# Edge counts, then edge sums, in a fused graph kernel on one core: leftover banks copied first, copies split over two engines, fewer signals

## The chip, the cores and the metric

The kernel runs on one NeuronCore of a Trainium2 chip. Its engines are TensorE (PE, with its weight loads shown as PEld), VectorE (DVE), ScalarE (ACT), GpSimd (POOL) and SyncE (SP), each with an instruction stream of its own; they meet through semaphores. The metric is the device time of one execution in microseconds (us), given as the median of several.

## What is computed

The reference takes 625 nodes with 256 features and 10,000 edges sorted by their end node, and applies eight residual layers (graph convolutions and expert layers in turn). The change touches only the edge part of the first layer:

```python
x = x + _L0_gnn_ref(_layernorm(x, axis=-1), edge_attr_256, edge_attr_54, edge_attr_18, edge_index, ...)

def _L0_gnn_ref(x, gate_edge, feature1, feature2, edge_index, ...):
    src, dst = (edge_index[0], edge_index[1])
    f1 = feature1 @ w_f1a @ w_f1b * gate_edge
    h1 = jax.ops.segment_sum(x[src] * f1, dst, num_segments=N)
    ...
    f2 = f1 * gate_edge
    h2 = jax.ops.segment_sum(x[src] * f2, dst, num_segments=N)
```

Layers 2 and 3 use the same edges with counts of their own, so the kernel makes the 625 x 625 table of edge counts (how many edges lead from one node to another) once, here, with matmuls.

## The kernel before

Edges are taken in 20 quads of 500 (`NQ`), as four columns of 125 (`TP`). Nodes stand in five tiles of 125 (`NT`). A quad touches one or two node tiles, its windows; the table `m.windows` and packed words tell each engine which (`for_windows`, `word_of`). All of this is in `l0_gnn`, and it has two loops over the quads, one behind the other.

**Counting.** DVE writes one-hot rows of the end nodes in f16 (`onehot16`, L429), ACT and DVE write two "steep" tables each from the start nodes (L367, L435), and PE multiplies them in `tally`: per window and column one matmul into 500 columns of the bank of that node tile (L510) and one into 125 columns (L512), which collect the last node tile's columns in the "rest", banks 5 and 6. PE zeroes seven banks first and closes them afterwards with a zero matmul each (`zero_banks`, L959; the last one signals `counted`). `mark` (L967) is a one-by-one matmul into a corner of bank 7 whose only use is to increment a semaphore behind the matmuls before it; after each quad there is one for DVE (`ohd_free`) and one for ACT (`count_used`). There are four buffers of one-hots and steep tables.

**Hand-over.** ACT waits for `counted` and copies banks 0 to 4 and then the two leftover banks out (L379, L380, L382). PE waits for all of these copies (`countT`, 7), zeroes banks 0 to 4 and goes on to the sums.

**Sums.** Per quad: `features` is four matmuls of 54 rows (two in the array's lower rows, two in the upper) into banks 5 and 6 (L533), each one with an increment of `f1_made`, and a mark `feat_used` that lets SP reload the features. DVE multiplies their result by the gate rows (L461, semaphores `fg0` and `fg1`), by the gathered node rows (L466) and by the gate again (L473), and makes the one-hot rows in f32 (L451). `sums` multiplies one-hots and products into banks 0 to 4 (L542), four f32 matmuls of 512 columns per window, with a mark `msg_used` behind them. PE runs `features(q + 1)` ahead of `sums(q)`. DVE's code for this is a hardware loop of two turns over ten quads (`TURN`), PE's is written out. Gates lie in a ring of five (`GATES`), node rows, gathered by POOL (L343), in a ring of ten.

Ahead of all that PE transposes the normalised nodes (L192) and ACT copies them out (`norm_scalar`, L198 and L200), between its second and third steep table. PE's first zero matmul waits for that. `st.credit` gives a semaphore its first increments with no-ops.

## Time and profile before

| what | value |
|---|---|
| median of 3 runs | 957.35 us (957.33 to 964.75) |
| the profiled execution | 958.06 us |
| its span, first to last instruction | 956.1 us |
| mean granted clock of TensorE | 0.807 |
| PE busy | 735.4 us (77%) |
| DVE, POOL, ACT busy | 424.7, 272.6, 196.5 us |

The profile is of one execution; its times are from the start of the span. A busy time is the union of an engine's instructions. The granted clock is 1.00 at 2.4 GHz and 0.50 at 1.2 GHz. In a timeline, equal instructions in a row are merged into one line with their count, the length is that of the whole row, and the brackets hold the idle time of the engine before it. A row of stretches gives, in this order: from and to, length, busy time and count of PE, PEld, DVE, ACT and POOL, the granted clock, the share of the DMA engines and their GB/s. "issue" names time in which the engine waited for nothing that the profile shows.

### The profile page before, as it was taken

Reading aid. Unit: us, or ns where it says so; the run is one execution under the profiler, and the core shown is the slowest. Engines: PE = TensorE matmul, PEld = TensorE weight load, DVE = VectorE, ACT = ScalarE, POOL = GpSimd, SP = SyncE. Lnnn points to the kernel's source line nnn. Section 1 sums busy time; section 2 is a strip of 40 time slices with the busy share of each in tenths; the row PEclk is TensorE's granted clock in tenths of the full one; section 3 lists DMA queues with packets and bytes.
Section 4 is the critical chain, followed back from the end, with each engine's and each line's share of the span. In section 5 each row is a group of like instructions: output and inputs, shape, how many; then the busy total and the mean of one; then the engine's idle time right before and its main releaser. Section 6 shows DMA issues by size and latency. Waiting matters only on the chain. (4 is left out here: it accounts for less than half of the span.)

```text
span 956.1 us, 11849 instructions
## 1 busy us (share of the span) xinstructions
PE 735.4 (77%) x3172; PEld 513.4 (54%) x3173; DVE 424.7 (44%) x1192; ACT 196.5 (21%) x425; POOL 272.6 (29%) x245
## 2 busy tenths in 40 slices
PE   3979989998279386599589999594469970959976
PEld 1544434476257386466467777452458750634354
DVE  5838867553587655323312222414431115643510
ACT  4740000032121000166123333100022210110120
POOL 3788882000100487887040000101021215010000
PEclk8988999989579555599869999667569995976958
DMA  5979996099048233333022120100559952020001
GB/s 117 182 232 181 187 185 121 2 152 169 3 126 173 52 86 85 86 81 80 9 74 65 57 66 0 30 0 2 170 163 304 304 167 54 23 69 0 1 0 28
DMA packets 68705, 92.86 MB, mean 97 GB/s; under 512 B 23998, under 2 KB 53829, under 8 KB 67697
## 3 DMA queue, kind: packets, MB, share of 16 engines
q1 hardware_dynamic: 41710, 58.39, 25.7%
q0 software_dynamic: 22912, 26.42, 11.9%
q10 hardware_dynamic: 4026, 7.36, 2.4%
q8 instruction: 26, 0.43, 0.2%
q14 instruction: 31, 0.25, 0.1%
HBM read 83.71 MB, written 8.26 MB: 96 GB/s over the span
## 5 line engine op out<-in xcount | busy, mean ns | idle before, releaser
L1021 POOL DMA_INDIRECT l1g_G<-l_nodes,srci x80 | 103.0, 1288 | 30.5 <-issue 24.1
L542 PE MATMUL ps<-l0e_msg,l0e_oh 125*125 125x512 f32 x192 | 90.0, 616 | 2.0 <-DVE l0e_msg L473 1.9
L1175 PE MATMUL ps<-l1g_wg,er_flat 125*125 125x257 f32 x192 | 49.7, 406 | 10.7 <-ACT l1g_wg L1040 7.8
L542 PEld LDWEIGHTS ps<-l0e_msg,l0e_oh 125*125 125x125 f32 x192 | 35.3, 192 | 40.8 <-issue 40.3
L1295 DVE SCALAR_TENSOR_TENSOR l1f_acc<-ps,l1f_gate,l1f_acc 125x256 f32<-125x256 f32 x40 | 19.4, 484 | 84.2 <-PE ps L1269 84.2
L1284 ACT ACTIVATE l1f_h<-ps,l1f_coefs 128x313 f32<-128x313 f32 (+1 forms) x64 | 39.2, 613 | 56.5 <-PE ps L1273 56.5
L192 PE MATMUL ps<-ident,xn 125*128 125x125 f32 x70 | 14.6, 381 | 42.5 <-DVE xn L176 42.3
L1175 PEld LDWEIGHTS ps<-l1g_wg,er_flat 125*125 125x125 f32 x192 | 36.0, 196 | 17.4 <-issue 11.9
L343 POOL DMA_INDIRECT mask_s<-l_nodes,srci x32 | 41.2, 1287 | 9.7 <-issue 9.7
L1709 POOL DMA_INDIRECT l2f_xb<-l_nodes,l2f_who_i x18 | 17.2, 954 | 87.8 <-PE ps L1901 58.3
L1163 PE MATMUL ps<-l1g_at,ident 80*125 80x125 f32 x160 | 34.8, 420 | 5.2 <-DVE l1g_tick L1109 4.7
L1912 PE MATMUL ps<-l2f_xT,l2f_w 128*128 128x128 f32 x272 | 35.6, 287 | 4.0 <-issue 2.3
L1912 PEld LDWEIGHTS ps<-l2f_xT,l2f_w 128*128 128x128 f32 x272 | 33.8, 200 | 8.0 <-issue 7.5
L1163 PEld LDWEIGHTS ps<-l1g_at,ident 80*125 80x125 f32 x160 | 33.9, 331 | 6.1 <-DVE l1g_tick L1109 5.3
L192 PEld LDWEIGHTS ps<-ident,xn 125*128 125x128 f32 x70 | 11.8, 197 | 46.4 <-DVE xn L176 44.7
L1273 PE MATMUL ps<-xnT,l1f_w 128*128 128x312 f32 (+1 forms) x128 | 36.2, 442 | 0.6 <-DVE l1f_score L1398 0.6
L343 POOL DMA_INDIRECT er_flat<-l_nodes,srci x24 | 32.1, 1340 | 14.2 <-issue 14.2
L1269 PE MATMUL ps<-l1f_w,l1f_h 128*125 128x256 f32 x160 | 35.2, 379 | 0.0
L1922 PE MATMUL ps<-l2f_w,l2f_hT 128*128 128x256 f32 x136 | 33.6, 390 | 1.7 <-ACT l2f_hT L1750 0.8
L1273 PE MATMUL ps<-l1f_h,l1f_w 128*128 128x312 f32 (+1 forms) x128 | 34.3, 426 | 0.0
L1040 ACT ACTIVATE l1g_wg<-l1g_G,l1g_w 125x256 f32<-125x256 f32 x80 | 33.8, 493 | 0.1
L343 POOL DMA_INDIRECT count<-l_nodes,srci x24 | 31.3, 1302 | 7.3 <-issue 7.3
(491 smaller groups left out, 1397.4 us busy)
## 6 DMA issues: line engine op xcount, KB each, us to landing
l2f_w<-in_l2f_w SPq DMA_DIRECT2D x34, 512.0 KB, 5.2
er_flat<-in_edge_attr SPq DMA_DIRECT2D x20, 480.0 KB
l1f_w<-in_l1f_w SPq DMA_DIRECT2D x24, 256.0 KB
er_flat<-in_edge_attr SPq DMA_DIRECT2D x4, 1200.0 KB
er_flat<-end_rows SPq DMA_DIRECT2D x2, 2343.8 KB
l_results<-l2f_empty SPq DMA_DIRECT2D x1, 3328.0 KB
mask_s<-end_rows SPq DMA_DIRECT2D x1, 2343.8 KB
l_results<-l2f_yb ACTq DMA_DIRECT2D x17, 128.0 KB, 4.8
```

Source lines behind the costliest of these rows:

```text
L192: nc.tensor.transpose(out, m.xn[:, t, k * P:(k + 1) * P], m.ident[0:TP, 0:TP]).then_inc(st.sem("xn_turned"), 1)
L343: pool.indirect_dma_start(out=xg[b][:, u, :], out_offset=None, in_=table, in_offset=bass.IndirectOffsetOnAxis(ap=m.srci[:, 4 * q + u:4 * q ...
L542: nc.tensor.matmul(m.ps[0:TP, bass.ds(tile, 1), :].rearrange("p b c -> p (b c)"), oh[b][:, u, k * TP:(k + 1) * TP], msg[b][:, u, :, :].rea ...
L1021: pool.indirect_dma_start(out=G[:, e, :], out_offset=None, in_=table, in_offset=bass.IndirectOffsetOnAxis(ap=m.srci[:, e:e + 1], axis=0),) ...
L1040: ins = nc.scalar.activation(wg[h][:, u, 0:C], G[:, 4 * q + u, :], ACT.Copy, scale=w[:, 4 * q + u:4 * q + u + 1])
L1163: ins = nc.tensor.matmul(arow[c % 3][:, u // 4, u % 4 * TP:(u % 4 + 1) * TP], m.ident[0:ET, e:e + 1].to_broadcast([ET, TP]), at[:, :], sta ...
L1175: nc.tensor.matmul(m.ps[0:TP, bass.ds(tile, 1), 0:C + 1].rearrange("p b c -> p (b c)"), oh[:, h, u, k * TP:(k + 1) * TP], wg[h][:, u, :], ...
L1269: ins = nc.tensor.matmul(m.ps[0:TP, k % 8, 0:C], src[:, j, part * TP:(part + 1) * TP], w[:, j, :], start=j == 0, stop=j == kin - 1)
L1273: ins = nc.tensor.matmul(m.ps[:, k % 8, 0:b - a], w[:, j, c * P:(c + 1) * P], src[:, j, a:b], start=j == 0, stop=j == kin - 1)
L1284: nc.scalar.activation(hT[layer][e][:, c, a:b], m.ps[:, k % 8, 0:b - a], ACT.Relu, bias=bias, scale=scale)\
L1912: ins = nc.tensor.matmul(m.ps[:, 2 + c // 2 * 2 + h, (c % 2) * P:(c % 2 + 1) * P], w1[h][:, (k * 4 + c) * P:(k * 4 + c + 1) * P], xT[h][:, ...
L1922: ins = nc.tensor.matmul(m.ps[:, 6 + h, 0:C], hT[h][:, c, :], w2[h][:, c * C:(c + 1) * C], start=c == 0, stop=c == 3)
```

## The change

It does the following in the first layer's edge part.

- PE zeroes the banks in four steps, between its other waits, no longer all seven behind the last wait; ACT copies the transposed nodes before its first steep table.
- In counting, one mark a quad is left, and ACT waits for it too.
- After counting, PE closes banks 5 and 6 first and signals `rest_counted`; ACT copies them; then PE closes banks 0 to 4 and signals `counted`. ACT copies banks 0 to 2 and DVE banks 3 and 4.
- PE makes the features of quad 0 after `rest_out`, and zeroes banks 0 to 4 behind them, after `countT`. The credits of `fg0` and `fg1` come before DVE waits for `counted`.
- `features` increments `f1_made` twice, not four times, and has no mark; SP waits for `f1_made` to reload the features.

```diff
--- before.py
+++ after.py
@@ -310,7 +310,7 @@
                 sp.dma_start(wn[:, :, :], A["wn"].rearrange("p (k n) -> p k n", k=KC)).then_inc(s("attn_w"), 16)
                 with sp.Fori(0, NQ // GATES) as i:
                     for h in range(GATES):
-                        sp.wait_ge(s(f"feat_used{h}"), i + 1)
+                        sp.wait_ge(s("f1_made"), i * 2 * GATES + (2 * h + 2))
                         quad = A["featT"][:, bass.ds(i * GATES * 500 + h * 500, 500)]
                         quad = quad.rearrange("k (v u p) -> k u v p", v=2, u=2)
                         for u, (k0, k1) in enumerate(FEET):
@@ -362,24 +362,23 @@
 
                 def steepen(q):
                     if q >= 4:
-                        act.wait_ge(s(f"count_used{q % 4}"), q // 4)
+                        act.wait_ge(s(f"ohd_free{q % 4}"), q // 4 + 1)
                     for u in range(2):
                         ins = nc.scalar.activation(steep[q % 4][:, u, :], m.iota16[0:TP, 0:N], ACT.Relu,
                                                    bias=past[:, 4 * q + u:4 * q + u + 1])
                     ins.then_inc(s(f"steep{q % 4}"), 1)
 
-                for q in range(2):
-                    steepen(q)
                 norm_scalar(nc, m, act, st, bank=4)
-                for q in range(2, NQ):
+                for q in range(NQ):
                     steepen(q)
                 act.dma_start(m.rows[:, :], A["rows"][None, :].to_broadcast([P, NROW])).then_inc(s("rows_in"), 16)
+                act.wait_ge(s("rest_counted"), 1)
+                nc.scalar.activation(countT[:, 0:4, 4 * TP:N], m.ps[0:TP, 5, :].rearrange("p (t n) -> p t n", t=4)[:, :, 0:TP],
+                                     ACT.Copy).then_inc(s("rest_out"), 1)
+                nc.scalar.activation(countT[:, 4, 4 * TP:N], m.ps[0:TP, 6, 0:TP], ACT.Copy).then_inc(s("rest_out"), 1)
                 act.wait_ge(s("counted"), 1)
-                for t in range(NT):
+                for t in range(3):
                     nc.scalar.activation(countT[:, t, 0:4 * TP], m.ps[0:TP, t, 0:4 * TP], ACT.Copy).then_inc(s("countT"), 1)
-                nc.scalar.activation(countT[:, 0:4, 4 * TP:N], m.ps[0:TP, 5, :].rearrange("p (t n) -> p t n", t=4)[:, :, 0:TP],
-                                     ACT.Copy).then_inc(s("countT"), 1)
-                nc.scalar.activation(countT[:, 4, 4 * TP:N], m.ps[0:TP, 6, 0:TP], ACT.Copy).then_inc(s("countT"), 1)
                 act.dma_start(W[:, :], A["w_l0g"]).then_inc(s("w"), 16)
 
                 act.wait_ge(s("agg_made"), 1)
@@ -437,8 +436,10 @@
                         for_windows(dve, word, h % 2, m.windows, i * 4 + h, onehot16)
                         nc.vector.memset(tick[:, h:h + 1], 0.0).then_inc(s(f"ohd{h}"), 1)
 
+                st.credit(dve, "fg0", "fg1")
                 dve.wait_ge(s("counted"), 1)
-                st.credit(dve, "fg0", "fg1")
+                for t in range(3, NT):
+                    nc.vector.tensor_copy(countT[:, t, 0:4 * TP], m.ps[0:TP, t, 0:4 * TP]).then_inc(s("countT"), 1)
                 with dve.Fori(0, NQ // TURN) as i:
                     for h in range(TURN):
                         b, use = h % 2, i * (TURN // 2) + h // 2
@@ -457,7 +458,7 @@
                         for v in range(2):
                             if v == 0:
                                 dve.wait_ge(s(f"gate{r}"), turn * 32 + 32)
-                                dve.wait_ge(s("f1_made"), i * 4 * TURN + (4 * h + 4))
+                                dve.wait_ge(s("f1_made"), i * 2 * TURN + (2 * h + 2 + 2 * GATES))
                             nc.vector.tensor_tensor(fg[v][:, :, :], m.ps[0:TP, 5:7, v * C:(v + 1) * C],
                                                     gate[r][:, 2 * v:2 * v + 2, :], ALU.mult).then_inc(s(f"fg{v}"), 1)
                         dve.wait_ge(s(f"xg{h}"), (i + 1) * 64)
@@ -476,7 +477,7 @@
 
             @block.tensor
             def _(pe):
-                st.credit(pe, "msg_used0", "msg_used1", *[f"feat_used{h}" for h in range(GATES)])
+                st.credit(pe, "msg_used0", "msg_used1", *["f1_made"] * (2 * GATES))
                 pe.wait_ge(s("per_group"), 1)
                 nc.tensor.matmul(m.ps[0:1, 2, 0:NQ * NT], m.ones[0:TP, 0:1], per_quad[:, :, :].rearrange("p q t -> p (q t)"),
                                  start=True, stop=True).then_inc(s("groups"), 1)
@@ -495,10 +496,12 @@
                 norm_tensor(nc, m, pe, st, bank=4)
                 pe.wait_ge(s("vrow"), 3)
                 pe.wait_ge(s("wf"), 2)
+                zero_banks(nc, m, 2, 512, start=True)
+                zero_banks(nc, m, 4, 512, start=True, first=3)
                 pe.wait_ge(s("xnT_done"), XNT)
+                zero_banks(nc, m, 7, 512, start=True, first=4)
                 pe.wait_ge(s("tables"), 1)
-
-                zero_banks(nc, m, 7, 512, start=True)
+                zero_banks(nc, m, 3, 512, start=True, first=2)
                 with pe.Fori(0, NQ // 4) as i:
                     for h in range(4):
                         if h % 2 == 0:
@@ -517,10 +520,8 @@
                         pe.wait_ge(s(f"steepv{h}"), i * 2 + 2)
                         for_windows(pe, word, h % 2, m.windows, i * 4 + h, tally)
                         mark(nc, m).then_inc(s(f"ohd_free{h}"), 1)
-                        mark(nc, m).then_inc(s(f"count_used{h}"), 1)
-                zero_banks(nc, m, 7, 512, start=False).then_inc(s("counted"), 1)
-                pe.wait_ge(s("countT"), NT + 2)
-                zero_banks(nc, m, NT, 512, start=True)
+                zero_banks(nc, m, 7, 512, start=False, first=5).then_inc(s("rest_counted"), 1)
+                zero_banks(nc, m, NT, 512, start=False).then_inc(s("counted"), 1)
 
                 def features(q):
 
@@ -530,9 +531,10 @@
                         pe.wait_ge(s(f"fg{v}"), q + 1)
                     for v in range(2):
                         for u, (k0, k1) in enumerate(FEET):
-                            nc.tensor.matmul(m.ps[0:TP, 5 + u, v * C:(v + 1) * C], feat[r][k0:k1, v, :], wf[k0:k1, :],
-                                             start=True, stop=True).then_inc(s("f1_made"), 1)
-                    mark(nc, m).then_inc(s(f"feat_used{r}"), 1)
+                            ins = nc.tensor.matmul(m.ps[0:TP, 5 + u, v * C:(v + 1) * C], feat[r][k0:k1, v, :], wf[k0:k1, :],
+                                                   start=True, stop=True)
+                            if v:
+                                ins.then_inc(s("f1_made"), 1)
 
                 def sums(word, q):
                     b = q % 2
@@ -548,7 +550,10 @@
                     for_windows(pe, word, b, m.windows, q, window)
                     mark(nc, m).then_inc(s(f"msg_used{b}"), 1)
 
+                pe.wait_ge(s("rest_out"), 2)
                 features(0)
+                pe.wait_ge(s("countT"), NT)
+                zero_banks(nc, m, NT, 512, start=True)
                 for q in range(NQ):
                     if q % 2 == 0:
                         word = word_of(pe, m.words, q // 2)
@@ -953,9 +958,9 @@
     window(0)
 
 
-def zero_banks(nc, m, banks, width, start):
-
-    for b in range(banks):
+def zero_banks(nc, m, banks, width, start, first=0):
+
+    for b in range(first, banks):
         ins = nc.tensor.matmul(m.ps[0:TP, b, 0:width], m.zeros[:, 0:TP], m.zeros[:, 0:width], start=start, stop=not start,
                                skip_group_check=True)
     return ins
```

## Rows read from the trace of the kernel before

**Rows 1.** Stretches of the span: busy time and count per engine, PE clock, DMA.
```profile
20.80:27.50 6.70, 6.64 (x22) 3.49 (x23) 6.00 (x17) 3.60 (x6) 5.48 (x5) 0.50 0.97 208
27.50:60.50 33.00, 29.93 (x220) 19.62 (x218) 24.16 (x67) 22.59 (x31) 26.61 (x22) 1.00 0.80 182
...
65.10:78.70 13.60, 11.41 (x29) 5.68 (x30) 7.89 (x13) 0.38 (x2) 11.16 (x9) 0.50 1.01 240
78.70:188.60 109.90, 106.73 (x369) 48.22 (x367) 80.31 (x130) 0.00 (x0) 57.50 (x44) 1.00 0.72 137
```

**Rows 2.** Timeline of the start of counting: start us, length us, instruction, idle before.
```profile
16.30 2.94 ACT L367 ACTIVATE l0e_oh<-iota,l0e_past 125x625 f16<-125x625 f16 x4 [1.49 <-issue]
...
19.26 1.07 ACT L198 ACTIVATE xnT<-ps 128x500 f32<-128x500 f32 x2
...
20.86 3.21 PE L959 MATMUL ps<-zeros 1*125 1x512 bf16 x7 [5.12 <-ACT xnT L200]
...
22.74 0.06 DVE L438 MEMSET l0e_tick<- 1x1 f32 x1
...
24.00 0.68 PE L510 MATMUL ps<-l0e_oh,l0e_msg 125*125 125x500 f16 x1
```

**Rows 3.** Timeline: the marks behind a counted quad, and the next weight load.
```profile
28.14 0.08 PEld L967 LDWEIGHTS ps<-zeros 1*1 1x1 bf16 x2 [0.22 <-issue]
...
28.26 0.13 PEld L510 LDWEIGHTS ps<-l0e_oh,l0g_agg 125*125 125x125 f16 x1
```

**Rows 4.** Timeline of the hand-over from counting to sums.
```profile
60.57 1.72 PE L959 MATMUL ps<-zeros 1*125 1x512 bf16 x7
...
62.33 0.59 ACT L379 ACTIVATE l0g_countT<-ps 125x500 f32<-125x500 f32 x1 [6.41 <-PE ps L959]
...
63.76 0.68 DVE L451 TENSOR_TENSOR l0e_oh<-iota,dst 125x500 f32 x1 [7.57 <-issue]
...
64.68 0.63 ACT L380 ACTIVATE l0g_countT<-ps 125x500 f32<-125x500 f32 x1
65.15 0.33 ACT L382 ACTIVATE l0g_countT<-ps 125x125 f32<-125x125 f32 x1
...
65.53 2.39 PE L959 MATMUL ps<-zeros 1*125 1x512 bf16 x5 [3.24 <-ACT l0g_countT L382]
...
67.85 2.07 PE L533 MATMUL ps<-l0g_wf,l0e_feat 54*125 54x256 f32 x8
...
70.00 1.29 DVE L461 TENSOR_TENSOR er_flat<-ps,er_flat 125x512 f32<-125x512 f32 x2 [5.56 <-PE ps L533]
...
73.93 6.05 PE L542 MATMUL ps<-l0e_msg,l0e_oh 125*125 125x512 f32 x8 [0.34 <-DVE l0e_msg L473]
```

**Rows 5.** Timeline of one quad in the steady part of the sums.
```profile
107.89 1.13 PE L533 MATMUL ps<-l0g_wf,mask_s 54*125 54x256 f32 x8
...
108.95 0.07 PEld L967 LDWEIGHTS ps<-zeros 1*1 1x1 bf16 x1 [0.33 <-issue]
...
109.04 3.70 PE L542 MATMUL ps<-l0e_msg,l0e_oh 125*125 125x512 f32 x8
...
111.50 1.29 DVE L473 TENSOR_TENSOR l0e_msg<-l0e_msg,er_flat 125x512 f32<-125x512 f32 x2
...
113.91 3.70 PE L542 MATMUL ps<-l0e_msg,l0e_oh 125*125 125x512 f32 x8
```

**Rows 6.** Groups by line: a VectorE copy out of PSUM (mean ns of one second).
```profile
L679 DVE COPY count<-ps 125x500 f32<-125x500 f32 x2 | 1.4, 680 | 8.7 <-PE ps L603 8.7
```

**Rows 7.** Timeline at the turn of VectorE's loop of ten quads.
```profile
125.84 0.16 PE L967 MATMUL ps<-zeros 1*1 1x1 bf16 x1
...
130.36 0.68 DVE L451 TENSOR_TENSOR l0e_oh<-iota,dst 125x500 f32 x1 [7.64 <-issue]
...
132.39 1.13 PE L533 MATMUL ps<-l0g_wf,l0e_feat 54*125 54x256 f32 x8 [1.52 <-DVE er_flat L461]
...
134.89 3.69 PE L542 MATMUL ps<-l0e_msg,l0e_oh 125*125 125x512 f32 x8 [1.28 <-DVE l0e_msg L473]
```

## The prediction

> **What bounds the kernel now.** I read the table of stretches first [rows 1]. Edge counting runs to 60.5 us with TensorE (PE) busy 29.93 of its last 33.00 us, and edge sums run from 74 to 188.6 us with PE busy 106.73 of 109.90 us. VectorE (DVE) is busy 24.16 and 80.31 us there, so PE sets the pace of both. Between them lies a hand-over, and from 65.1 to 78.7 us the granted clock of PE is 0.50 (1.2 GHz) instead of 1.00 (2.4 GHz). The change works on this hand-over, on the start of counting, and on single marks. All of it stands before 189 us. What follows starts behind the barrier that ends the block and should move as a whole.
>
> Next, the timeline of the hand-over [rows 4]. Call T = 60.57 us the moment at which PE starts the seven closing zero matmuls. ScalarE (ACT) gets "counted" 1.76 us later (62.33), copies five banks and then the two leftovers, and its last copy starts at 65.15 us and lasts 0.33. PE sits idle 3.24 us until 65.53, then zeroes five banks at the low clock (2.39 us) and only then makes the features of quad 0 (67.85, 2.07 us). DVE has its one-hot columns at 63.76, but its first product waits for the features until 70.00. The product's two halves take 1.29 us, PE's second features wait for them, and its sums of quad 0 start at 73.93 and take 6.05 us. The same eight matmuls take 3.70 us at full clock [rows 5].
>
> **The hand-over, step by step.** After the change the leftovers (banks 5 and 6) close first. Two zero matmuls at full clock are part of the 7-fold row: of its 1.72 us I estimate 0.2 as the tail of the last one, so 0.22 each, 0.43 for two, 0.63 with the tail. ACT starts its two leftover copies at about T+0.7. The row of the first lasts until the next starts 0.47 us later (64.68 to 65.15), then 0.33 [rows 4], so they end at T+1.5. PE is busy with the other five banks until T+1.7 anyway, so this signal is no wait: features of quad 0 start at T+1.7 and end at T+2.8 (1.13 us at full clock [rows 5]). They need nothing more: the credits of fg are now given before DVE waits, and features of quad 0 were loaded long ago. Next, "counted" comes at T+1.76 as now. ACT copies three banks at a spacing of 0.47 (62.33 to 64.68 for five [rows 4]), the last 0.59 long: done at T+3.3. DVE copies two. Its nearest row is a copy of the same shape out of the same memory, 680 ns [rows 6]: done at T+3.1, or T+3.6 if they did not overlap at all. So the copies end at T+3.3. PE zeroes five banks until T+4.6, no longer on DVE's way: queued behind PE's new wait for countT are features of quad 1, which wait longer for DVE. On DVE the two copies stand ahead of the loop; the 1.43 us between counted and its first one-hot (62.33 to 63.76) was sequencer work, which runs while the copies do. So the one-hot stays at T+3.2 and ends at T+3.9 (0.68 long). The first product then starts at T+4.0. Before it stood at T+9.43 (70.00). **Gain 5.4 us.** Bounds: if nothing overlaps, the two copies add 1.36 us (gain 4.1); if the one-hot moves no later and the copies are fully hidden, 5.5.
>
> **The clock.** The low stretch followed 3.24 us of idle PE [rows 1, 4]. After the change PE's idle pieces are 0.6 us (before the zeroing), 0.8 us (until features of quad 1, at T+5.4) and 1.4 us (until the sums of quad 0, at T+8.0). A similar set of idle pieces stands at the turn of DVE's loop, 1.52 us and 1.28 us with features between [rows 7], and there the granted clock stayed 1.00 [rows 1]. So I take full clock: sums of quad 0 take 3.70 instead of 6.05 us. **Gain 2.3 us.** If the clock falls again, this term is 0, and the next features cost 0.9 more (2.07 against 1.13 us); the nearest rows give 0 to 2.3, since the fall may also last less than before.
>
> **The start of counting.** Now ACT makes four steep tables first, turns xn at 19.26, and PE waits 5.12 us for it, then zeroes seven banks from 20.86 to 24.07 at the low clock; its first counting matmul is at 24.00 [rows 2]. DVE had the first one-hots ready at 22.80. With ACT's three copies first (from 16.30, 1.07 us for two of them, so done by about 17.8) the zeroing ends before 20 us and PE starts at about 22.85, 1.15 us earlier. The steep tables of quad 0 come at about 19.3 instead of 17.8, still ahead of 22.8. But the clock rises at 27.5 [rows 1]. If it rises at the same time, 1.15 us at half rate are worth 0.6. If the rise moves along, 1.15. If it comes as long after PE's start as now (20.86 to 27.5 is 6.6 us), it comes at 29.5, and 2.0 us more at half rate cost 1.0: a loss of 0.4. I take **0.6**, the middle, with -0.4 and 1.15 as ends. The count itself stays bound by PE; DVE's lead on it grows smaller by no more than this.
>
> **Marks.** In counting two marks follow each quad, and the next weight load comes 0.12 us after the first (28.14 to 28.26 [rows 3]); after a single mark it comes 0.09 us later (108.95 to 109.04 [rows 5]). So the second costs 0.03: 20 quads, **0.6 us**; ends 0 and 20 x 0.09 = 1.8. ACT's steep tables now wait for the other mark, which ended 0.03 later: nothing. In the sums the mark behind the features goes. Its load starts 0.33 us after the last feature load has ended, and the sums' load 0.09 after it [rows 5]. I take 0.09 per quad and not the 0.33, since these match the time that PE needs to finish: the mark's load at 108.95 stands near the end of the features (107.89 + 1.13 = 109.02), and the sums would wait for that too. Of 20 quads the first is counted above and two stand in DVE's turn, where PE waits for DVE: 17 x 0.09 = **1.5 us**. Ends: 0, and 17 x 0.2 = 3.4, if the sums' load could also run under the tail of the last features (0.2 us, as for the zero matmuls above). DVE doesn't take over: it ends a quad's products at 111.50 + 1.29 = 112.79, PE needs them at 113.91 [rows 5]. SyncE's reload of features now waits for f1_made, which comes 0.1 us earlier, and the gates' loads queue behind it: no loss. PE's program starts with five more no-ops for the credits, long before anything waits for it.
>
> The Trainium skill, "TensorEngine Tiling (Array Packing)", Key Properties, says that a change of tiling mode drains TensorE; features use 54 of 64 rows in two halves and the sums 125 rows, so by that rule the drain stays and the mark is worth 0.09 per quad; without a drain it would be 0.2 and the sum below 1.9 us larger. The trace agrees where it can: the first counting matmul, of 125 rows, stands at 24.00, the end of the one-row zeroing (20.86 + 3.21 = 24.07), though its one-hots were ready at 22.80 [rows 2].
>
> **Sum.** 5.4 + 2.3 + 0.6 + 0.6 + 1.5 = 10.4 us. The profiled execution takes 958.06 us (span 956.1 and 1.96 around it), which gives 947.7. The median of the runs shown, 957.35, is 0.71 lower: **947.0 us**. A change of 1% (9.6 us) is about what I call measurable here, so the forecast is just beyond it.
>
> **Rivals.**
> 1. *The clock falls again in the hand-over.* For: from T+2.8 to T+8.0 PE has 2.8 us of idle in 5.2 us, more than in the turn. Against: no single piece is near 3.24 us. Price: 1.7 us (the sums of quad 0 half at the low clock) to 3.2 (all of it and one set of features). Gain about 8.2: 949.2 us.
> 2. *Counting starts earlier but in the slow part.* The zeroing that used to run just before counting (3.21 us) is gone, so the clock rises later; gain there -0.4 instead of 0.6, in all 9.4: 948.0 us.
> 3. *The increments cost by themselves.* If every signal taken from the matmuls saved time: features lose two increments and a mark's. That they serialise would show as products starting late after the last feature; but the first product starts 0.08 us after the features end (67.85 + 2.07 to 70.00 [rows 4]). At most 0.05 of this can go, x 20 = 1.0 more: 946.0 us. The Trainium skill, "TensorE: Matmul & The Clock Gate", The cost: per-tile semaphore tail, gives about 26 ns per increment, and two of them in 20 quads would be the same 1.0 us, as an estimate.
> 4. *DVE's code comes late (slower).* At its loop's turn DVE is silent 7.64 us until 130.36 though its buffer came free at 125.84, and PE then waits 1.52 + 1.28 = 2.8 us [rows 7]. Now DVE idles through the hand-over (6 us), so a late piece of code at the loop's first pass would be hidden. After the change that cover is gone, and the body starts two instructions later. Each such silence on the path costs 4.5 us (from 125.84) to 7.6; at 7.6, two of them make the change slower: 947.0 + 15.2 = 962.2 us. Against: the first pass shows no gap besides its waits.
> 5. *The turn of DVE's loop moves.* The same silence, 2.8 us more or less for PE: 944.2 or 949.8 us.
>
> **Chances.** Forecast 0.55, rival 1 0.22, rival 2 0.10, rival 3 0.05, rival 4 0.03, rival 5 0.05. The span's mean granted clock is 0.807, so PE runs at the low clock in stages behind 189 us too, and such a stretch can come out a little longer or shorter when all moves by 10 us; I count on up to 2 us either way from that. Unknown terms alone reach from 10.4 - 1.3 - 1.0 - 0.6 - 1.5 = 6.0 (951.3) to 10.4 + 0.1 + 0.55 + 1.2 + 1.9 = 14.15 (943.2), and rivals 1 to 3 and 5 end inside. I take these bounds, which leaves out about 1 in 10 and some of the later stages' spread. The range is 943.2 to 951.5. Faster by over 1% is anything under 947.8: two thirds of the forecast's case, rival 3 and some of the rest, 0.50. Within 1%: 0.46. Slower: 0.04.
>
> **What would show it.** In the new trace: the first counting matmul near 22.9 us; the closing zeros near 59.4; one mark a quad there; features of quad 0 two microseconds behind T and at full clock; DVE's first product at T+4.0; sums of quad 0 at T+8.0 and 3.7 us long; a quad of one window every 4.78 us where it was 4.87 (109.04 to 113.91); the last sums 10 us earlier. I am wrong if the first product stands behind T+5.5, if the clock row shows a low stretch there, or if quads keep their 4.87 us.

## The result and the profile after

| what | value |
|---|---|
| before, same chip, 20 runs | 959.28 us (951.83 to 965.22) |
| after, 20 runs | 953.71 us (947.93 to 960.16) |
| ratio after to before | 0.9948, 95% interval 0.9922 to 0.9973 |
| profiled execution of after | 956.28 us, span 954.3 us, granted clock 0.808 |

The change makes the kernel faster by 5.0 us (2.6 to 7.5), half of the 10.4 us of the forecast, and the 953.7 us lie above the range that was given (943.2 to 951.5). Single executions of either kernel spread over 12 to 13 us, and the median of three that stood for the kernel before was 1.9 us too low.

First, the hand-over. The timeline of after, where T = 59.40 us is the start of the closing zeros; it answers to [rows 4], where T was 60.57:

```profile
59.40 1.72 PE L964 MATMUL ps<-zeros 1*125 1x512 bf16 x7
...
60.08 0.59 ACT L376 ACTIVATE l0g_countT<-ps 125x500 f32<-125x500 f32 x1 [5.28 <-PE ps L964]
...
61.05 1.13 PE L534 MATMUL ps<-l0g_wf,l0e_feat 54*125 54x256 f32 x8
61.16 0.59 ACT L381 ACTIVATE l0g_countT<-ps 125x500 f32<-125x500 f32 x1 [0.33 <-PE ps L964]
61.16 1.26 DVE L442 COPY l0g_countT<-ps 125x500 f32<-125x500 f32 x2 [6.51 <-PE ps L964]
...
62.40 0.68 DVE L452 TENSOR_TENSOR l0e_oh<-iota,dst 125x500 f32 x1
...
62.76 1.29 PE L964 MATMUL ps<-zeros 1*125 1x512 bf16 x5 [0.57 <-ACT l0g_countT L381]
62.99 1.28 DVE L462 TENSOR_TENSOR er_flat<-ps,er_flat 125x512 f32<-125x512 f32 x2
...
64.42 1.61 PE L534 MATMUL ps<-l0g_wf,l0e_feat 54*125 54x256 f32 x8 [0.38 <-DVE er_flat L462]
...
66.92 6.08 PE L544 MATMUL ps<-l0e_msg,l0e_oh 125*125 125x512 f32 x8 [0.88 <-DVE l0e_msg L474]
```

The rest banks are copied from T+0.7, the features of quad 0 run at T+1.65 and at full clock, the two copying engines work side by side, and DVE's first product starts at T+3.59 (forecast T+4.0, in before T+9.43). The sums of quad 0 start at T+7.52 (forecast T+8.0, in before T+13.37). But they last 6.08 us and not 3.70. The stretches of after say why (columns as in [rows 1]):

```profile
19.30:27.30 8.00, 5.22 (x20) 3.07 (x21) 6.04 (x18) 4.83 (x8) 6.50 (x5) 0.50 0.99 196
27.40:59.30 31.90, 28.49 (x193) 18.82 (x191) 23.21 (x67) 21.66 (x30) 25.52 (x21) 1.00 0.84 182
62.00:64.90 2.90, 1.95 (x11) 1.09 (x11) 2.90 (x6) 0.70 (x2) 2.29 (x3) 1.00 1.12 270
65.00:71.70 6.70, 5.82 (x12) 2.47 (x9) 5.91 (x10) 0.00 (x0) 5.48 (x5) 0.50 1.00 306
...
126.40:133.20 6.80, 5.37 (x8) 2.16 (x7) 6.16 (x11) 0.00 (x0) 5.58 (x5) 0.50 0.89 194
...
183.40:954.30 770.90, 573.52 (x2508) 432.76 (x2506) 294.98 (x912) 159.71 (x368) 162.87 (x152) 0.78 0.32 83
```

From 19.3 to 27.3 us the clock is 0.50, then 1.00 up to the hand-over. It is 0.50 again from 65 to 71.7 us: the low stretch is half as long as before (6.8 against 13.6 us) but lies over the sums of quad 0. There is a second one from 126.4 us, at the turn of DVE's loop, where the first trace had none. The timeline there, against [rows 7]:

```profile
123.28 0.16 PE L972 MATMUL ps<-zeros 1*1 1x1 bf16 x1
...
123.37 0.68 DVE L452 TENSOR_TENSOR l0e_oh<-iota,dst 125x500 f32 x1 [7.93 <-issue]
...
125.39 1.15 PE L534 MATMUL ps<-l0g_wf,l0e_feat 54*125 54x256 f32 x8 [1.95 <-DVE er_flat L462]
...
127.97 6.28 PE L544 MATMUL ps<-l0e_msg,l0e_oh 125*125 125x512 f32 x8 [1.43 <-DVE l0e_msg L474]
```

The start of counting, against [rows 2]. PE zeroes in pieces beside its other work and no longer just ahead of counting; its first counting matmul, which waits for DVE, comes 1.92 us earlier (22.08 against 24.00). Of that 1.06 us is the start of the whole program, which wanders by up to 1.4 us from trace to trace (DVE writes the first table words, which the counting loops wait for, at 17.22 us here and at 18.28 in before).

```profile
14.60 0.86 PE L964 MATMUL ps<-zeros 1*125 1x512 bf16 x3
...
16.65 1.51 PE L964 MATMUL ps<-zeros 1*125 1x512 bf16 x4 [1.19 <-ACT xnT L200]
...
22.08 0.67 PE L513 MATMUL ps<-l0e_oh,l0e_msg 125*125 125x500 f16 x1 [3.92 <-DVE l0e_tick L437]
```

The steady part of the sums, against [rows 5]. These are PE's rows:

```profile
74.08 3.70 PE L544 MATMUL ps<-l0e_msg,l0e_oh 125*125 125x512 f32 x8
...
77.80 1.13 PE L534 MATMUL ps<-l0g_wf,mask_s 54*125 54x256 f32 x8
...
78.86 3.70 PE L544 MATMUL ps<-l0e_msg,l0e_oh 125*125 125x512 f32 x8
...
84.00 7.13 PE L544 MATMUL ps<-l0e_msg,l0e_oh 125*125 125x512 f32 x16 [0.29 <-DVE l0e_msg L474]
```

A quad of one window takes 4.78 us (74.08 to 78.86), as forecast. The next takes 5.14: its sums wait for DVE, which made two one-hots for the two windows that follow. In the trace of before the same two quads took 4.87 and 4.97.

### The profile page after: what moved, and what is told of

Same layout as the page of the kernel before. It is cut to its first block and busy times, and to the rows that moved or that the text cites. A ratio compares the mean times of both kernels' runs of the same rounds, so it can differ in the third digit from the quotient of the medians.

```text
span 954.3 us, 11794 instructions
## 1 busy us (share of the span) xinstructions
PE 733.4 (77%) x3132; PEld 512.3 (54%) x3133; DVE 425.8 (45%) x1194; ACT 195.4 (20%) x423; POOL 270.8 (28%) x245
## 3 DMA queue, kind: packets, MB, share of 16 engines
q0 software_dynamic: 22912, 26.42, 11.7%
## 5 line engine op out<-in xcount | busy, mean ns | idle before, releaser
L544 PE MATMUL ps<-l0e_msg,l0e_oh 125*125 125x512 f32 x192 | 92.6, 631 | 3.4 <-DVE l0e_msg L474 3.0
L192 PE MATMUL ps<-ident,xn 125*128 125x125 f32 x70 | 14.6, 384 | 42.3 <-DVE xn L176 42.3
```

Of the source, the lines that this page charges most:

```text
L192: nc.tensor.transpose(out, m.xn[:, t, k * P:(k + 1) * P], m.ident[0:TP, 0:TP]).then_inc(st.sem("xn_turned"), 1)
L544: nc.tensor.matmul(m.ps[0:TP, bass.ds(tile, 1), :].rearrange("p b c -> p (b c)"), oh[b][:, u, k * TP:(k + 1) * TP], msg[b][:, u, :, :].rea ...
```

## The experiments

All were taken on one core; each ratio is to the kernel before on the same chip. It isn't the quotient of the two medians (for e1 that would be 0.9916, not 0.9942), and gains in us are worked out from the ratio. The table sorts the traces by stage. All columns are microseconds and come from timelines like those above: from the moment at which DVE writes the first table words to the closing zeros (T), from T to the sums of quad 0, from there to the features of quad 2 (this holds the clock term), from sums to sums of quads 9 to 11 (the turn), from the features of quad 2 to the start of the last matmul of the sums, and all behind that, where every kernel has the same code.

| trace | counting | T to sums 0 | sums 0 | turn | rest of sums | behind them |
|---|---|---|---|---|---|---|
| before | 42.3 | 13.37 | 6.07 | 12.7 | 108.0 | 768.1 |
| e9 before again | 44.2 | 13.36 | 6.37 | 15.5 | 110.8 | 774.4 |
| e2 start alone | 44.5 | 13.36 | 6.24 | 15.7 | 111.0 | 774.1 |
| e3 marks alone | 42.7 | 13.36 | 6.77 | 16.5 | 111.2 | 774.1 |
| e1 hand-over alone | 42.4 | 7.76 | 4.67 | 14.8 | 110.1 | 766.4 |
| after | 42.2 | 7.52 | 6.10 | 15.7 | 110.3 | 770.9 |
| e4 after again | 42.1 | 7.52 | 5.89 | 15.2 | 109.9 | 765.6 |
| e5 fillers at start | 42.7 | 7.52 | 6.28 | 15.4 | 109.9 | 774.8 |
| e6 fillers, hand-over | 42.2 | 7.73 | 3.62 | 15.2 | 109.6 | 767.9 |
| e7 fillers at turn | 43.2 | 7.72 | 5.92 | 13.5 | 108.0 | 766.1 |
| e10 one engine | 42.0 | 8.64 | 4.89 | 12.6 | 107.2 | 769.4 |
| e8 no turn | 42.2 | 7.80 | 5.85 | 9.7 | 104.4 | 764.3 |
| e11 no turn, fillers | 42.4 | 10.86 | 3.62 | 9.7 | 104.2 | 774.0 |
| e12 the same, and start | 42.1 | 7.73 | 3.61 | 9.7 | 104.2 | 777.3 |

**e1_hand: the hand-over alone.** Counting, its marks and the sums' signals as before.

```diff
-                zero_banks(nc, m, 7, 512, start=False).then_inc(s("counted"), 1)
-                pe.wait_ge(s("countT"), NT + 2)
-                zero_banks(nc, m, NT, 512, start=True)
+                zero_banks(nc, m, 7, 512, start=False, first=5).then_inc(s("rest_counted"), 1)
+                zero_banks(nc, m, NT, 512, start=False).then_inc(s("counted"), 1)
...
+                pe.wait_ge(s("rest_out"), 2)
                 features(0)
+                pe.wait_ge(s("countT"), NT)
+                zero_banks(nc, m, NT, 512, start=True)
```

> The kernel before with the hand-over alone changed (leftover banks closed and copied first, copies over two engines, features of quad 0 ahead of the zeroing). In the one trace of the changed kernel VectorE's first product stands 3.6 us behind the closing zeros and was at 9.4 before, and the clock fell all the same, from 64.9 to 71.8 us. Theory A (the hand-over gives its whole 5.8 us and the clock gives nothing, since the gaps that are left in it still let it fall): first product at T+3.6, sums of quad 0 at T+7.5 and 6.0 us long, time 5 to 6.5 us below the kernel before. Theory B (the gain of the hand-over is mostly given back in the sums, above all at the turn of VectorE's loop): same T+3.6, but the sums as a whole get 2 us or more longer and the time is only 2 to 4 us below. Theory C (my forecast): sums of quad 0 are 3.7 us long and the gain is 7.7 us.

Measured: 952.66 us against 960.74, ratio 0.9942 (0.9909 to 0.9975), 5.6 us faster (2.4 to 8.7). In the trace the product stands at T+3.59 as in after. All of the gain that could be measured in whole times is in this part.

**e2_start: the start of counting alone.**

```diff
-                for q in range(2):
-                    steepen(q)
                 norm_scalar(nc, m, act, st, bank=4)
-                for q in range(2, NQ):
+                for q in range(NQ):
...
+                zero_banks(nc, m, 2, 512, start=True)
+                zero_banks(nc, m, 4, 512, start=True, first=3)
                 pe.wait_ge(s("xnT_done"), XNT)
+                zero_banks(nc, m, 7, 512, start=True, first=4)
                 pe.wait_ge(s("tables"), 1)
-                zero_banks(nc, m, 7, 512, start=True)
+                zero_banks(nc, m, 3, 512, start=True, first=2)
```

> The kernel before with only the start of counting changed (transposed nodes copied first, banks zeroed between other waits). Theory A (the zero matmuls that ran just before counting are gone, so PE starts earlier but spends longer at the low clock): first counting matmul some 0.9 to 1.1 us earlier relative to VectorE's table words, stretch of counting at 0.50 longer by about as much or more, end of counting 0 to 0.6 us earlier, time within 1 us of the kernel before. My forecast: 0.6 us faster, with -0.4 to 1.15 as ends.

Measured: 960.19 us, ratio 1.0026 (0.9988 to 1.0064): no gain. PE starts 0.86 us earlier after the table words (4.86 us against 5.72), and then stops. In the timeline of e2, "issue" ends the idle time, so no semaphore that the profile shows holds PE:

```profile
27.66 0.42 PE L510 MATMUL ps<-l0e_oh,l0g_agg 125*125 125x500 f16 x1
...
30.21 0.21 PE L512 MATMUL ps<-l0e_oh,l0g_agg 125*125 125x125 f16 x1 [2.13 <-issue]
```

**e3_marks: the marks and increments alone.**

```diff
                         mark(nc, m).then_inc(s(f"ohd_free{h}"), 1)
-                        mark(nc, m).then_inc(s(f"count_used{h}"), 1)
...
-                                             start=True, stop=True).then_inc(s("f1_made"), 1)
-                    mark(nc, m).then_inc(s(f"feat_used{r}"), 1)
+                            if v:
+                                ins.then_inc(s("f1_made"), 1)
```

> The kernel before with only the signals changed (one mark a quad in counting, none of its own for the features). Theory A: 4.78 us per quad of one window instead of 4.87, 0.02 to 0.03 less per counted quad, together 1.5 to 2.1 us faster. Rival: VectorE has become late in the quads with two windows and at its turn, so that part of it is lost and the sums are only 0.5 to 1.2 us shorter.

Measured: 961.58 us, ratio 1.0004 (0.9962 to 1.0045). The interval would hold a gain of 3.6 us, so the forecast's 2.1 can't be excluded from this run; the stages decide (below).

**e4_after: the whole change again,** unchanged code, beside the three parts.

> The changed kernel once more, for a second trace and for times beside the same runs of the kernel before. If the single parts add up: e1 + e2 + e3. If the clock decides: in this trace the low stretches around the hand-over and the turn of VectorE's loop stand elsewhere or are missing, and the sums are 113.3 us long (66.9 to 180.3 in the first trace) only if the clock falls at the turn, else about 110.9.

Measured: 951.55 us, ratio 0.992 (0.9887 to 0.9954), 7.7 us faster. With the first comparison that makes two intervals, 2.6 to 7.5 and 4.4 to 10.9 us.

**e5 to e7: keep the clock up.** A filler is a matmul of old numbers into bank 7, which nobody reads: it computes nothing that is used. Each kernel is after with fillers where PE idles: ahead of counting (e5), in the hand-over (e6), at the turn (e7).

```diff
+def fill(nc, m, count):
+    for _ in range(count):
+        nc.tensor.matmul(m.ps[0:TP, 7, 0:500], m.iota16[0:TP, 0:TP], m.iota16[0:TP, 0:500], start=True, stop=True,
+                         skip_group_check=True)
# e5: fill 5 and 2 ahead of two waits, 16 behind the last zeroing before counting
# e6:
                 features(0)
+                fill(nc, m, 2)
                 pe.wait_ge(s("countT"), NT)
                 zero_banks(nc, m, NT, 512, start=True)
+                fill(nc, m, 3)
...
+                    if q == 0:
+                        fill(nc, m, 6)
# e7: the same, for q == TURN: 7 ahead of features(q + 1) and 5 behind them
```

> The changed kernel with 23 filler matmuls (125 rows, 500 columns, f16, into an unused part of bank 7) in PE's idle time ahead of counting. They compute nothing that is used. If the low clock is what eats the earlier start of counting: granted clock 1.00 through the first quads, their starts 1.3 us apart instead of 2.4, counting (37.3 us from its first matmul to the closing zeros in the traces of the changed kernel) 1.5 to 2.5 us shorter, time 1.5 to 2.5 us less. Rival: PE is held by VectorE's tables or by its own instruction stream there, and counting gets shorter by less than 0.7 us.

Measured: 951.39 us, ratio 0.9881 (0.984 to 0.9922). The first two quads run at full clock, 1.3 us apart instead of 2.4. Then PE stops, as in e2, and the count ends 42.7 us after the words instead of 42.2. Its timeline, PE only:

```profile
26.04 0.22 PE L518 MATMUL ps<-l0e_oh,l0g_agg 125*125 125x125 f16 x1
28.14 0.16 PE L982 MATMUL ps<-zeros 1*1 1x1 bf16 x1 [1.89 <-issue]
```

The stop seems to be a wait for code: the DMA queue q8, of kind "instruction", has one 16 KB packet here, from 25.11 to 26.48 us, and PE goes on 1.7 us after it has landed. This is that queue (packets, MB, share of the DMA engines) in the stretch from 25.0 to 26.5 us:

```profile
q8 instruction: 1, 0.02, 5.7%
```

Behind the stop the clock is low as well:

```profile
28.20:31.50 3.30, 3.04 (x12) 2.01 (x13) 3.23 (x10) 1.52 (x2) 2.69 (x3) 0.50 1.10 177
```

So the lower ratio isn't from counting; on 6 runs its interval overlaps that of e4.

> The changed kernel with 11 filler matmuls in the idle pieces of the hand-over (2, 3 and 6). They compute nothing that is used. If the clock term of the forecast failed only because those pieces still let the clock fall: clock 1.00 from 62 to 75 us, sums of quad 0 3.7 us long instead of 6.1, time 2.0 to 2.4 us less than the changed kernel. If the fall has another cause, the sums of quad 0 stay at 5 to 6 us.

Measured: 954.6 us, ratio 0.9923 (0.9883 to 0.9963). In the trace the clock stays at 1.00 and the sums of quad 0 are short:

```profile
62.66 0.64 PE L976 MATMUL ps<-iota 125*125 125x500 f16 x2
63.30 1.29 PE L968 MATMUL ps<-zeros 1*125 1x512 bf16 x5
64.52 0.85 PE L976 MATMUL ps<-iota 125*125 125x500 f16 x3
65.30 1.13 PE L534 MATMUL ps<-l0g_wf,l0e_feat 54*125 54x256 f32 x8
66.36 1.48 PE L976 MATMUL ps<-iota 125*125 125x500 f16 x6
67.67 3.60 PE L544 MATMUL ps<-l0e_msg,l0e_oh 125*125 125x512 f32 x8
```

The column "sums 0" goes from 6.10 and 5.89 to 3.62 us: full clock there is worth the 2.3 us of the forecast, but after the change it doesn't come by itself. In the whole time 2.3 us don't show beside the spread.

> The changed kernel with 12 filler matmuls (7 and 5) in PE's two idle pieces at the turn of VectorE's loop. They compute nothing that is used. If the fall of the clock there (seen in the traces of e1 to e4 and of the changed kernel, not in that of the kernel before) costs 2.3 to 2.5 us: quad 10's sums 4.9 us to the next instead of 7.4, time 2 us less than the changed kernel. Rival: fillers that come late stand ahead of the features of quad 11 and cost as much as they save, within 1 us.

Measured: 951.23 us, ratio 0.989 (0.9845 to 0.9936). The silence of DVE is as long (7.67 us), the clock stays up, and the turn takes 13.5 us instead of 15.2 to 15.7:

```profile
124.44 0.68 DVE L452 TENSOR_TENSOR l0e_oh<-iota,dst 125x500 f32 x1 [7.67 <-issue]
124.45 1.69 PE L976 MATMUL ps<-iota 125*125 125x500 f16 x7
...
128.96 3.69 PE L544 MATMUL ps<-l0e_msg,l0e_oh 125*125 125x512 f32 x8 [0.17 <-issue]
```

**e8_no_turn: after, with DVE's loop written out.**

```diff
-                with dve.Fori(0, NQ // TURN) as i:
+                for i in range(NQ // TURN):
```

> The changed kernel with VectorE's loop of two turns over ten quads written out as twenty quads. If the silence at the turn (7.2 to 8.9 us in six traces) is its jump back and the fetch of its code: no silence, no idle PE there, sums of quads 9 to 11 start 9.9 us apart instead of 15.2 to 15.7, time 4 to 6 us less than the changed kernel. If VectorE is late there for another reason (a buffer, a gate load), the two idle pieces of PE stay and the time is within 1 us. If written-out code costs more fetches, new silences stand elsewhere.

Measured: 945.18 us, ratio 0.9856 (0.9807 to 0.9905): the lowest ratio of all, 14 us (9 to 19) under the kernel before. On 6 runs its interval just overlaps that of e4; the stages show the gain without the spread, 9.7 us at the turn instead of 15.2 to 15.7. The silence is gone. Where DVE idled 7.93 us up to the one-hot of the turn, it idles 3.48 and waits for a buffer, and then 0.18; PE's sums follow each other at 4.78 us:

```profile
118.44 0.68 DVE L452 TENSOR_TENSOR l0e_oh<-iota,dst 125x500 f32<-125x500 f16 x1 [3.48 <-PE ps L972]
119.21 3.70 PE L544 MATMUL ps<-l0e_msg,l0e_oh 125*125 125x512 f32 x8
...
123.31 0.68 DVE L452 TENSOR_TENSOR l0e_oh<-iota,dst 125x500 f32<-125x500 f16 x1 [0.18 <-issue]
123.99 3.70 PE L544 MATMUL ps<-l0e_msg,l0e_oh 125*125 125x512 f32 x8
```

**e9_before: the kernel before, once more:** was the full clock at the turn of [rows 7] the rule?

> The kernel before once more, for a second trace. If its first trace was a lucky draw at the turn of VectorE's loop: the clock falls there, sums of quads 9 to 11 start 15 us apart or more instead of 12.7, and the sums after quad 0 take some 110.5 to 111 us instead of 108.0. If the changed kernel made the turn worse: again 12.7 and 108.0.

Measured: span 966.1 us, clock 0.799. The turn of this second trace of the same code:

```profile
131.50 0.68 DVE L451 TENSOR_TENSOR l0e_oh<-iota,dst 125x500 f32 x1 [7.85 <-issue]
...
133.53 1.13 PE L533 MATMUL ps<-l0g_wf,l0e_feat 54*125 54x256 f32 x8 [1.74 <-DVE er_flat L461]
...
136.03 6.34 PE L542 MATMUL ps<-l0e_msg,l0e_oh 125*125 125x512 f32 x8 [1.28 <-DVE l0e_msg L473]
```

The same waits as in [rows 7], and sums of 6.34 us instead of 3.69. The low clock at the turn belongs to the kernel before as well; its first trace was the lucky one. The hand-over has a surprise too: the clock fell at 62.88 us (T+1.68), as the 3.24 us of idle time began and not behind them. PE had been busy for 5.54 of the 5.60 us ahead of it:

```profile
57.20:62.80 5.60, 5.54 (x37) 3.33 (x36) 0.00 (x0) 0.00 (x0) 4.66 (x4) 1.00 0.93 328
```

**e10_one_engine: after, with ACT copying all five banks.**

```diff
-                for t in range(3):
+                for t in range(NT):
...
-                for t in range(3, NT):
-                    nc.vector.tensor_copy(countT[:, t, 0:4 * TP], m.ps[0:TP, t, 0:4 * TP]).then_inc(s("countT"), 1)
```

> The changed kernel with ScalarE copying all five banks, VectorE none. Five copies at 0.47 us end 0.9 us later than three, so PE zeroes its banks later (T+4.3 to T+5.6) and reaches the features of quad 1 at about the time at which VectorE has made room for them (T+5.0). VectorE's first product stays at T+3.6 or comes some 0.1 earlier. If the split matters only through the zeroing: sums of quad 0 at most 0.7 us later, time within 0.7 us of the changed kernel. Rival: the split is a large part of the hand-over's gain (over 1.5 us).

Measured: 954.59 us, ratio 0.9921 (0.9896 to 0.9946). From its timeline (T = 59.26):

```profile
62.85 1.28 DVE L460 TENSOR_TENSOR er_flat<-ps,er_flat 125x512 f32<-125x512 f32 x2
...
63.58 2.39 PE L962 MATMUL ps<-zeros 1*125 1x512 bf16 x5 [1.53 <-ACT l0g_countT L381]
...
67.90 4.87 PE L542 MATMUL ps<-l0e_msg,l0e_oh 125*125 125x512 f32 x8
```

The product still starts at T+3.59; PE idles 1.53 us instead of 0.57 before zeroing, and the sums start 1.1 us later (T+8.64). This is a bound for what two engines are worth, and most of it can be the clock: here it fell at T+4.20, in after at T+5.54, and the five zero matmuls took 2.39 us instead of 1.29. DVE's products were ready at T+7.3 (66.54 us); at full clock PE would have been done with the zeroing and the features by some 66.0 us (an estimate, 63.58 + 1.29 + 1.13), and the sums could have started as early as in after. The whole time shows no difference. The big step is the order: rest banks first, features of quad 0 ahead of the zeroing.

**e11_no_turn_fill and e12_no_turn_fill_start: the parts together.** e11 is e8 with the fillers of e6, e12 adds those of e5.

> e8 and e6 together: VectorE's loop written out, and fillers in the hand-over. If the two effects are independent: sums of quad 0 are 3.6 to 3.7 us long, no silence at the turn, end of the sums 2.2 us before that of e8 counted from VectorE's table words, time 2 us below e8.

Measured: 952.06 us, ratio 0.9866 (0.9817 to 0.9915). In its trace the clock fell anyway, at 62.7 us, although the profile shows PE busy without a break from 57 us on:

```profile
57.00:60.00 3.00, 3.00 (x21) 1.97 (x21) 0.00 (x0) 0.00 (x0) 2.41 (x2) 1.00 0.98 362
60.00:62.60 2.60, 2.60 (x16) 1.34 (x14) 1.39 (x3) 2.14 (x5) 2.25 (x2) 1.00 0.93 229
62.70:69.40 6.70, 6.70 (x19) 3.15 (x19) 5.17 (x10) 0.06 (x1) 5.34 (x5) 0.50 1.05 335
```

Then the fillers themselves ran at the low clock and stood in front of the sums, which started at T+10.86 instead of T+7.5.

> e11 with the fillers ahead of counting as well. In e5 the first two quads ran at full clock but PE then stood still for 1.9 us at 28 us, where code was being fetched, and counting gained nothing. If PE's instruction stream is what holds it there: again nothing, time within 1 us of e11. If that stop was an accident of that kernel's layout: counting 1.5 to 2.5 us shorter.

Measured: 955.66 us, ratio 0.9897 (0.9846 to 0.9949). Its clock stayed at 1.00 through the hand-over, its sums end earliest of all (at 175.8 us; in after at 183.4), and yet its span is 953.1 us, since the unchanged code behind them took 777.3 us. Fillers are no safe gain: neither shows a gain over e8.

## Why the prediction was half right

**The hand-over, forecast 5.4 us: right.** 5.84 us in the pair (T+9.43 to T+3.59). DVE's copy took 0.63 us and not 0.68, and overlapped with the sequencer's work as assumed.

**The clock, forecast 2.3 us: this step failed.** I argued that no single idle piece was near 3.24 us, and that the turn of the loop, with pieces of 1.52 and 1.28 us, had kept a clock of 1.00. In after it fell at 64.9 us behind idle pieces of 0.57 and 0.38 us. Rival 1 is what happened. The evidence from the turn was one draw. Of ten traces with the loop and no fillers at the turn, eight show the low clock there, with pieces as in [rows 7]; the two that don't are before and e10.

The premise behind the step was one draw too. I took 3.24 us of idle time for what brings the clock down, since in before the fall (65.06 us) stands near their end. Of the 14 traces 12 have a fall in the hand-over, and in five of them (e9, e1, e7, e8, e11) it came at T+1.7 to T+3.2 with at most 0.15 us of idle PE in the 5.6 us ahead. In e8, whose hand-over has the code of after:

```profile
55.50:61.10 5.60, 5.46 (x36) 3.33 (x36) 0.08 (x1) 0.83 (x3) 4.48 (x4) 1.00 0.96 306
```

The clock fell at 61.13 us. All 11 traces without fillers in the hand-over have a fall, whatever its idle pieces; of the three with fillers e6 and e12 have none and e11 has one. So idle time alone doesn't decide it. What does is open: one-row zero matmuls and features run there in every kernel, and no run takes them away. What did change with the hand-over is how long the clock stays low: 13.7 to 17.1 us in the four traces of the old one, 6.8 to 10.2 in the seven of the new one without fillers there.

The term measured: sums 0 took 6.07, 6.37, 6.24 and 6.77 us with the old hand-over, 6.10, 5.89, 6.28, 5.92, 5.85 and 4.67 with the new (without fillers there and without e10): 6.36 and 5.79 on the mean, so 0.6 of the 2.3 us, and less than the scatter of either row. e6 shows what it would have been.

The Trainium skill, "TensorE: Matmul & The Clock Gate", A second HAM failure mode: psum-queue depth-cycling, tells of a kernel whose short idle pieces between groups of matmuls were frequent enough to make the clock go up and down. The trace of after agrees: PE was busy for 1.95 us of the 2.90 ahead of the fall. Those of e1, e7, e8, e9 and e11 don't, and there the measurement decides: PE was busy for 5.45 us or more of 5.60. Either way my argument from the longest single gap was too weak.

**The start of counting, forecast 0.6 us: about 0.1 in the pair, and within the scatter.** Words to end of count is 42.29 us in before and 42.18 in after. In this pair rival 2 is what happened: the clock rose 10.2 us after the words (17.22 to 27.4) instead of 9.2 (18.28 to 27.5), so PE counted for 5.3 us at half rate instead of 3.5, and the 0.86 us of early start were spent there. But the later rise is no rule. With the old start it came 9.2, 11.7, 11.0 and 11.1 us after the words (before, e9, e3, e1), with the new one and no fillers there 8.0 to 11.0. Counting took 42.9 us on the mean of those four and 42.3 on the mean of seven with the new start (after, e4, e6, e7, e8, e10, e11), while two traces of before differ by 1.9.

Full clock alone doesn't shorten the count. In e5 it was there from the start, but PE stopped for 1.9 us in its first pass through the loop, and the clock then was low from 28.2 to 31.6 us. PE stopped behind its 24th to 26th counting matmul in e2 (2.1 us), e5, e12 (1.6) and e11 (0.5). In these four PE was due at its 25th counting matmul before the 16 KB packet of the instruction queue q8 had landed, or at most 0.8 us after that, and behind the stop it went on 1.5 to 1.8 us after the landing: in e2 28.72 and 30.21 us, in e5 26.48 and 28.14. In the other ten the 25th starts 1.2 to 2.9 us after the landing, and PE doesn't stop. So by the rows an earlier or faster PE waits for its code here; no run moved the packet.

**The marks of counting, forecast 0.6 us: nothing.** A plain quad fell from 1.34 to 1.31 us (a mark every 1.34 us at 41.58, 42.92, 44.26 in before; 40.51, 41.82, 43.14 in after). But the quads that hold the turn of PE's loop or two windows gained nothing or grew (the one behind 38.09 us from 3.49 to 3.56 us, the one behind 44.26 from 2.44 to 2.52), and PE's idle time at the turn, which "issue" ends, went from 0.70 and 0.71 us to 0.72 to 0.76. From the mark behind the fifth quad to the last it is 26.6 us in both. "The count stays bound by PE" was my premise; at these places PE waits for nothing that the profile shows, and a matmul less is not a shorter loop.

**The marks of the sums, forecast 1.5 us: 0.55.** The 0.09 per quad is right (4.87 to 4.78). I said that DVE does not take over, from one plain quad. With two windows ahead DVE has two one-hots to write, and those quads went from 4.97 to 5.14 and from 4.97 to 5.22 us. All quads without the first and the turn: 91.06 to 90.50 us. This one holds in every trace: "rest of sums" less "turn" is 95.3 us in the four with the old marks and 94.4 to 94.7 in the ten with the new. The row that I gave for a drain between the tilings (24.00 against 24.07 us, [rows 2]) shows only that a matmul follows the one ahead of it; no run here separates a drain.

**Rivals 3 to 5.** 3, increments with a price: no quad is shorter than the mark explains. 4, DVE's code late at the first pass: no, the one-hot follows the copies at once. 5, the turn moved: its silence is 7.93 against 7.64 us, but for PE the turn took 15.7 us against 12.7, of which 2.6 is the low clock in its sums (6.28 against 3.69). The Trainium skill, "Runtime: NRT & Kernel Launch", Instruction fetch mechanics, says that a taken branch to code outside the nearest pages waits for a fetch. The traces fit: the silence stands at the jump back of DVE's sums loop in all 11 traces that have it, 7.2 to 8.9 us, and the three without the jump have none. In each of the 11 one 8 KB packet of the "instruction" queue q14 falls into the silence, and DVE goes on 2.7 to 3.2 us after it has landed. In after it runs from 120.15 to 120.65 us and DVE goes on at 123.37; this is the queue from 120 to 121 us:

```profile
q14 instruction: 1, 0.01, 3.1%
```

In e8, e11 and e12 q14 has no packet between 114.2 and 131.8 us.

**The sum.** 5.84 + 0.6 + 0.1 + 0 + 0.55 = 7.1 us, against 5.0 (2.6 to 7.5) and 7.7 (4.4 to 10.9) measured. The forecast lay 6.7 us too low. Worked out from this trace alone, with its clock term of 0: terms 10.4 - 6.5 = 3.9, the base 959.28 - 957.35 = 1.9, and 0.9 is left for the spread. All three small terms came out below what I took for them, but inside their own ends. The range is where two more things failed: I gave the clock term an end of 0 and then left that end out of the range. With it the gain reaches down to 6.0 - 2.3 = 3.7 us and the time up to 953.65 (957.35 - 3.7), next to the 953.71 that were measured. And it had no room for the base.

## What to carry to other kernels

Where two stages share buffers, empty first what the next stage's first step needs: that order brought the sums forward by 4.7 us here (T+13.37 to T+8.64), and splitting the copies over two engines by at most 1.1 more. Ask what a trace shows only once: a clock level at one turn, or the idle piece that happens to stand beside a fall, is a draw, and gains below 1% need tens of runs or the same stage in several traces. Before counting removed signals as time, look at the quads with most work for the other engines and at what the instruction stream waits for.

## What the hardware showed that I had not expected

**Unchanged code takes different times.** The same instructions behind the sums took 764 to 777 us. The last stretch of after, 770.90 us, stands above; here are e4, the same kernel, and e12:

```profile
183.90:949.50 765.60, 569.51 (x2508) 430.32 (x2506) 294.69 (x912) 159.65 (x368) 163.15 (x152) 0.78 0.32 84
```

```profile
175.80:953.10 777.30, 579.76 (x2508) 435.51 (x2506) 295.09 (x912) 160.03 (x368) 163.21 (x152) 0.77 0.32 82
```

The counts are equal, and DVE, ACT and POOL are busy for the same time; PE's busy time is 568 (e8) to 580 us, and the mean clock 0.78 to 0.77, so it is presumably where PE's low stretches fall. Between two traces of one kernel it is 5.3 us (after and e4) and 6.3 us (before and e9), as much as the whole change is worth. What sets where the low stretches fall, no run here tells.

**A loop's jump can cost 8 us of silence.** DVE's ten written-out quads turn with 7.2 to 8.9 us of silence, and written out twice they run through; the column "turn" falls by 5.5 to 6 us. About 3 of these are the waiting (before and e10, with full clock at the turn, took 12.7 and 12.6 us against 9.7), most of the rest is the low clock that came with it in the other traces. That is as much as the whole hand-over gave, and [rows 7] had shown the silence as "issue" from the start.

**A full PE doesn't promise the clock.** In e11 it fell after 5.6 us without an idle gap, in e7, e8, e9 and e1 with 0.05 to 0.15 us of idle time in as long a stretch; one-row zero matmuls and features were among what ran. In e6 and e12 the same order kept it.
